# Spreading the inverse sums of a softmax: four fp32 products, or a turn to 8 rows and two rounded products

### Which function is being tuned?

```python
scores = (einsum('bhqd,bkhd->bhqk', q_nope, k_nope) + einsum('bhqr,bkr->bhqk', q_rope, k_rope)) * scale
scores = where(good[:, None, :, :], scores, NEG)
attn = softmax(scores, axis=-1)
out = einsum('bhqk,bkhd->bqhd', attn, v).reshape(b, lq, H * HD)
return out @ W_o
```

### What was edited?

The reciprocal is followed by two steps on VectorE that split it into a rounded high part and a rounded remainder, eight columns `r_parts` for the four heads. TensorE turns them to 8 rows in the half bank that the spread used, VectorE copies the rows to `r_rows`, and two products over 8 partitions, with a constant matrix `r_heads` of zeros and ones that picks the high and the low row of each head, spread them. `r_heads` is made once, before the loop. The turn of a quad is issued one turn of the loop earlier than its spread. `spread_r` moves into an arena shared with other stages; nothing else in it changes.

```diff
@@ TensorE
             def spread_inverse2(p):
+                pe.wait_ge(sem("attn2_r_rows_ready"), p + 1)
+                for j in range(2):
+                    ins = pe.matmul(ps[:, 6, T + j * P:T + (j + 1) * P],
+                                    r_heads[:, 2 * j:2 * j + 2, :].rearrange("p e c -> p (e c)"), r_rows[:, p % 2, :],
+                                    start=True, stop=True)
+                ins.then_inc(sem("attn2_r_spread"), 1)
+
+            def turn_inverse2(p):
                 pe.wait_ge(sem("attn2_r_ready"), p + 1)
                 if p == 0:
                     pe.wait_ge(sem("q_fill_read"), ALL_FILLS.index(("rope", 1, 6)) + 1)
                 else:
-                    pe.wait_ge(sem("attn2_oT_ready"), p)
-                for h in range(4):
-                    e, j = h % 2, h // 2
-                    ins = pe.matmul(ps[e * KVC:(e + 1) * KVC, 6, T + j * P:T + (j + 1) * P],
-                                    ersum[:, p % 4, h:h + 1].to_broadcast([P, KVC]), ident[:, :], start=True, stop=True)
-                ins.then_inc(sem("attn2_r_spread"), 1)
+                    pe.wait_ge(sem("attn2_r_moved"), p)
+                pe.transpose(ps[0:8, 6, T:T + P], r_parts[:, p % 4, :].bitcast(F32), ident[:, :]
+                             ).then_inc(sem("attn2_r_turned"), 1)
...
                             ins = pe.transpose(ps[:, 4 + h // 2, j * P:(j + 1) * P], E[p % 4][:, h, c * P:(c + 1) * P],
                                                ident[:, :])
                     ins.then_inc(sem("attn_e_turned"), 1)
+                    turn_inverse2(p)
@@ VectorE
             move_xnT("attn2")
+            ch.do(V.tensor_tensor(r_heads, ident[0:8, 0:4].unsqueeze(2).to_broadcast([8, 4, KVC]),
+                                  ident[0:8, 4:8].unsqueeze(2).to_broadcast([8, 4, KVC]), ALU.add))
...
                     dve.wait_ge(sem("attn_e_ready"), p + 1)
                     if p >= 4:
-                        dve.wait_ge(sem("attn2_r_spread"), p - 3)
-                    V.reciprocal(ersum[:, p % 4, :], esum[:, p % 4, :]).then_inc(sem("attn2_r_ready"), 1)
+                        dve.wait_ge(sem("attn2_r_turned"), p - 3)
+                    ch.do(V.reciprocal(ersum[:, p % 4, :], esum[:, p % 4, :]))
+                    ch.sync()
+                    ch.do(V.tensor_copy(r_parts[:, p % 4, 0:4], ersum[:, p % 4, :]))
+                    ch.sync()
+                    V.tensor_tensor(r_parts[:, p % 4, 4:8], ersum[:, p % 4, :], r_parts[:, p % 4, 0:4].bitcast(F32),
+                                    ALU.subtract).then_inc(sem("attn2_r_ready"), 1)
                 p = i - 3
...
                                     spread_r[p % 2][:, :], ALU.mult).then_inc(sem("attn2_oT_ready"), 1)
                 p = i - 2
+                if 0 <= p < QUADS:
+                    dve.wait_ge(sem("attn2_r_turned"), p + 1)
+                    if p >= 2:
+                        dve.wait_ge(sem("attn2_r_spread"), p - 1)
+                    V.tensor_copy(r_rows[:, p % 2, :], ps[0:8, 6, T:T + P]).then_inc(sem("attn2_r_rows_ready"), 1)
```

More of the change, by code:

```diff
@@ L220, in build @@
         q_hi, q_lo = rounded([P, 4, 2, S], at=0), rounded([P, 4, 2, S])
+        r_heads, r_rows, r_parts = rounded([8, 4, KVC], at=30 * 1024), rounded([8, 2, P]), rounded([P, 4, 8])
         small = arena("small", 16 * 1024)
@@ L235, in build @@
         o3T = [small([P, P]) for _ in range(2)]
+        spread_r = [small([P, T], at=9 * 1024 if j == 0 else None) for j in range(2)]
         k3 = [small([P, S], at=0 if j == 0 else None) for j in range(2)]
@@ L292, in build @@
         esum, ersum = (sb(n, [P, 4, 4]) for n in ("esum", "ersum"))
-        spread_r = [sb(f"spread_r{j}", [P, T]) for j in range(2)]
         own_rows = sb("own_rows", [P, 4])
```

### Where does the old version spend its time?

How to read it: one execution, slowest core, us unless ns; L and a number is a source line. 1 busy time by engine, 2 the same in 40 slices (tenths; PEclk the granted TensorE clock), 3 DMA queues, 4 the chain that set the end, 5 groups by cost and what they waited for, 6 DMA issues and landing times.

```text
span 347.8 us, 5312 instructions; the slowest of 8 cores (344.9 to 347.8 us)
## 1 busy us (share of the span) xinstructions
PE 290.0 (83%) x1882; PEld 227.3 (65%) x1882; DVE 213.9 (62%) x552; ACT 160.3 (46%) x334; POOL 137.6 (40%) x96
## 2 busy tenths in 40 slices
PE   0146689889977799999883999999898897899996
PEld 0022465579946686776573799998584675478885
DVE  3948966859758625243485887777697596353121
ACT  0465647245212455634760355554332556176742
POOL 2001426008310532500290488886322810049980
PEclk9999858999999889999995699999999999999999
DMA  6999844344300000000063165447228000287500
GB/s 172 228 291 342 289 140 134 96 151 119 109 0 2 0 0 2 0 3 1 3 181 90 44 184 184 139 116 206 102 73 290 2 0 2 93 270 256 199 2 15
DMA packets 13566, 39.38 MB, mean 113 GB/s; under 512 B 2603, under 2 KB 4139, under 8 KB 13323
## 3 DMA queue, kind: packets, MB, share of 16 engines
q1 hardware_dynamic: 13539, 39.04, 36.5%
HBM read 38.90 MB, written 0.13 MB: 112 GB/s over the span
## 4 chain that ended last, share of the span: by engine, by line
PE 55%; DVE 18%; issue 3%; ACT 3%; POOL 2%; DVEq 0%; POOLq 0%
PE ps L948 14%; PE ps L960 7%; PE ps L1207 6%; PE ps L1223 4%; PE ps L1048 4%; PE ps L1092 2%; PE ps L1081 2%; PE ps L1067 2%; DVE h_hi L1644 2%; PE ps L1131 2%; DVE ps L1640 2%; DVE small L1638 1%; PE ps L1029 1%; PE ps L1050 1%; PE ps L801 1%
## 5 line engine op out<-in xcount | busy, mean ns | idle before, releaser
L422 POOL TENSOR_TENSOR rounded<-raw,rounded 128x768 fp32r<-128x768 f32 (+1 forms) x43 | 74.7, 1750 | 52.2 <-ACT rounded L494 52.1
L948 PE MATMUL ps<-x_hi,rounded 128*128 128x256 f32 x312 | 52.6, 291 | 0.5 <-ACT x_hi L512 0.5
L415 POOL TENSOR_TENSOR rstd<-rtmp,neghalf 128x2 f32<-128x2 f32 (+1 forms) x10 | 7.4, 738 | 105.2 <-DVE rtmp L1263 81.7
L948 PEld LDWEIGHTS ps<-x_hi,rounded 128*128 128x128 f32 x312 | 43.6, 195 | 1.1 <-DVE x_hi L1315 0.7
L494 ACT CAST rounded<-raw 128x768 fp32r<-128x768 f32 (+1 forms) x43 | 33.6, 794 | 18.8 <-PE ps L960 18.5
L960 PE MATMUL ps<-rounded,h_hi 128*128 128x256 f32 x172 | 30.3, 300 | 4.5 <-DVE h_hi L1644 4.3
L598 ACT ACTIVATE small<-ps 128x256 f32<-128x256 f32 x43 | 16.5, 384 | 34.0 <-PE ps L948 33.9
L948 PE MATMUL ps<-x_lo,rounded 128*128 128x256 f32 x156 | 31.9, 287 | 0.0
L960 PEld LDWEIGHTS ps<-rounded,h_hi 128*128 128x128 f32 x172 | 24.6, 200 | 7.7 <-DVE h_hi L1644 7.5
L1638 DVE TENSOR_TENSOR small<-ps,small 128x256 f32<-128x256 f32 x43 | 18.1, 420 | 18.0 <-ACT small L598 9.7
L772 PE MATMUL ps<-zero,ident 128*128 128x512 bf16 x110 | 26.6, 398 | 0.0
(11 more groups left out here) (310 smaller groups left out, 618.3 us busy)
## 6 DMA issues: line engine op xcount, KB each, us to landing
raw<-in_moe_w SPq DMA_DIRECT2D x35, 384.0 KB, 3.8
big<-in_moe_w SPq DMA_DIRECT2D x10, 768.0 KB, 7.5
raw<-in_moe_w SPq DMA_DIRECT2D x6, 768.0 KB, 7.4
big<-in_Wo SPq DMA_DIRECT2D x1, 2048.0 KB, 16.1
raw<-in_moe_w SPq DMA_DIRECT2D x8, 256.0 KB, 2.7
big<-in_WuqT SPq DMA_DIRECT2D x1, 768.0 KB, 12.3
big<-in_w1T SPq DMA_DIRECT2D x1, 704.0 KB, 8.0
big<-in_w3T SPq DMA_DIRECT2D x1, 704.0 KB, 11.7
```

The lines of the kernel that those rows point to most:

```text
L422: G.tensor_tensor(w_lo[n % SPLIT][:, 0:width], raw[:, n % RAW, 0:width], w_hi[n % SPLIT][:, 0:width].bitcast(F32), ALU.subtract).then_inc( ...
L948: ins = pe.matmul(ps[:, c % GU, j * T:(j + 1) * T], w[j][:, k, :], v[:, k, :], start=(i == 0), stop=(i == len(passes) - 1))
```

### How fast was the old version?

| what | us |
|---|---|
| three runs | 352.16, 353.55, 364.64 (median 353.55) |
| the profiled execution | 349.56 |
| its span on the slowest core | 347.8 |
| TensorE busy in the span | 290.0 (83%) |
| VectorE busy | 213.9 (62%) |
| ScalarE busy | 160.3 (46%) |
| the loop of the second attention | about 118 to 169.5 us from the start of the span |

### What happened to the run time?

Change in run time: +1.8%.

The changed kernel takes 359.38 us (median of 4 runs, 357.32 to 363.55) against 352.9 us (4 runs, 352.16 to 364.64). The ratio is 1.0181, with an interval of 1.0115 to 1.0247. It leaves out executions in which cores of one die ran in a slower state, such as the longest of each kernel. So the changed kernel is slower, outside the range that was predicted; whether by more than 2%, the interval leaves open. The profiled execution took 357.32 us; its slowest core spans 355.5 us, where the kernel before had 347.8.

What follows compares the result with a forecast made beforehand. TensorE was taken to set the pace in the second attention's loop. Saving 2.3 us there and giving back about 1.4 us through VectorE left 0.9 us saved: 352.5 us, range 349.5 to 355.5 us.

Steps and rivals of the forecast that it cites:

- a saving of 0.9 us: Whole kernel: 2.3 us saved on TensorE less about 1.4 us given back through VectorE, 0.3% of the kernel.
- what the two steps cost: VectorE behind each quad's reciprocal: two small steps, about 0.4 us with waits, from 0.18 us for one such step.
- the clock: TensorE behind its longer waits in the second attention's loop: the prediction has no term for a slower clock.
- The gain: TensorE, each quad: one turn and two rounded products, about 0.3 us against 0.59; 2.3 us saved over eight quads.
- The hand-offs: Second attention's loop: copy hidden from the sixth turn on; three turns before lose 0.6, 0.2 and 0.6 us, about 1.4.
- The strongest way to a slower kernel: Turn, copy and spread exposed in every quad: TensorE waits about 0.6 us each, 2.5 us more, 356 us; no separate chance.

### Why was the prediction wrong?

It forecast 352.5 us, from a saving of 0.9 us; the kernel took 359.38 us against 352.9, a ratio of 1.0181.

**The main cause.** The two new steps on VectorE that split the reciprocals into a high and a low part, a cast and a subtraction of four columns, wait for GpSimd. The loop treats eight quads (four heads and 128 queries each). In turn 4 VectorE reads a filled bank of queries, which releases two additions of 1.24 us on GpSimd, and then comes to the two steps for quad 3. They took 1.19 us each instead of 0.17 and 0.16, each ending with one of GpSimd's additions. TensorE's wait before its next product (the spread of quad 2) grew from 0.75 to 3.18 us, its granted clock fell from 1.00 to 0.50 at the end of that wait, and the stretch from the row extremes of quad 4 (VectorE's first work on its scores) to those of quad 5 grew from 6.29 to 10.55 us: 4.26 of the 5.37 us by which the whole loop grew. With the steps made before the read of the bank, in that turn alone and with all work the same, the stretch was 6.44 us and the kernel took 1.0038 of the time before. With the two steps alone added to the kernel before, the kernel took 1.0133 of it; with the whole change except the two steps, 0.9998.

The Trainium skill, SBUF — State Buffer, section Who interferes with whom, says that GpSimd shares one pair of ports with VectorE, that a cast within SBUF can contend for it, that an operation with two SBUF inputs contends with a GpSimd instruction that reads SBUF, and that the one issued later blocks until the first has finished. The traces agree: 1.19 us for both kinds beside GpSimd, 0.18 us for a reciprocal beside it, and 0.27 us for the cast that reads from PSUM.

**The step that failed: what the two steps cost.** The prediction priced them at about 0.4 us with the waits between them, from the reciprocal of 0.18 us, a row of VectorE with four columns. That is right for six quads of eight. In turn 4, where TensorE waited for VectorE, they took 2.4 us from the end of the reciprocal to the end of the second step, 2 us more than forecast. The prediction named only VectorE's rows of that turn. In the trace before, GpSimd's two additions start at 139.05 us, 0.11 us after the start of the reciprocal, just where the new steps were to stand (core 1 before):

```profile
139.05 2.50 POOL L452 TENSOR_TENSOR big<-big 64x512 f32<-64x512 f32 x2 [6.40 <-DVE big L1680]
```

A reciprocal was the wrong stand-in: with two more reciprocals in place of the cast and the subtraction the stretch grew by 0.42 us, which is just the 0.4 us that was forecast, and the kernel took 1.0031 of the time before. The trace before even had the right rows, in a later stage in which GpSimd makes six subtractions in a row (core 1 before, the POOL line and the three of VectorE from its timeline):

```profile
172.38 10.76 POOL L422 TENSOR_TENSOR rounded<-raw,rounded 128x768 fp32r<-128x768 f32 x6
...
179.87 1.54 DVE L1608 TENSOR_SCALAR rt<-rt 128x2 f32<-128x2 f32 x1
181.45 0.17 DVE L1610 RECIPROCAL rt<-rt 128x2 f32<-128x2 f32 x1
...
185.02 0.17 DVE L1623 TENSOR_SCALAR act<-act 128x16 f32<-128x16 f32 x1
```

An operation of VectorE on two columns takes 1.54 us while GpSimd works, a reciprocal of two columns beside the same work 0.17 us, and an operation of the same kind as the first, on 16 columns, 0.17 us once GpSimd is done at 183.14 us. These rows write other tiles than the two new steps do, so it isn't their tile that makes the steps wait.

**The term that was missing: the clock.** The prediction counted a longer wait of TensorE as its length only, and put the clock behind it at nothing, without a reason. With 20 products of zeros on TensorE in that wait the clock stayed at 1.00, and the loop was 57.51 us instead of 59.42 although those products ran past the end of the wait. Taken from the end of the wait on (core 1), the fallen clock costs 2.0 us up to the next row extremes and 0.9 us in the following stretch. So of the 5.06 us by which the two stretches grew, somewhat over half is the clock, and the rest the wait.

**The gain was mis-sized.** What TensorE saves by one turn and two rounded products in place of four fp32 products was put at 0.3 us a quad, 2.3 us in all. The two rounded products take 0.36 us together, 0.18 us each for 128 columns, where 0.06 to 0.12 each was assumed from products of 256 columns at 0.12 us. With the turn (0.11 us) this is 0.47 us against 0.59: 0.12 us a quad, 1 us in all.

**The hand-offs were placed rightly, in the main.** The prediction held that the turn, the copy and the spread would be hidden from the sixth turn of the loop on and exposed in three turns before, by 0.6, 0.2 and 0.6 us. With the collision of turn 4 taken away by the reordering, TensorE of core 1 waited 0.74 us before the first of these spreads, where it hadn't waited before, and 0.72 and 1.01 us before the other two instead of 0.63 and 0.75: later by 0.7, 0.1 and 0.3 us. From the next spread on no wait stood before it. The strongest way to a slower kernel that was named, this chain exposed in every quad, didn't come about: the stretches from quad 6 on are shorter than before (5.55 against 5.65 us, 14.16 against 14.46), and with the two steps left out the whole loop is 53.70 us against 54.05. The danger was named in the wrong place. And even without the collision the saving of 0.9 us wasn't there: the reordered kernel's loop took 54.20 us.

**What stays open.** The loop explains 5.4 of the 6.5 us between the medians. Part of the rest may be the other turn in which the two steps meet GpSimd, turn 1. They take about 1.2 us each there too, on all eight cores, but on seven of them little can be seen of it: TensorE waits about 2 us for the low parts of the queries from GpSimd there anyway, and the median stretch from quad 1 to 2 is 6.47 against 6.25 us. On the eighth, the slowest core of the profiled execution, VectorE made the row extremes of quad 2 directly behind the two steps, TensorE waited 2.15 us before its first spread with the clock at 0.50 behind it, and the loop took 62.15 us against a median of 59.42. The reordered kernel, which leaves turn 1 as it is, shows the same on one core of its profiled execution: a loop of 57.41 us against a median of 54.20, and a span of 354.0 us where the other seven cores span 346.5 to 350.7. So turn 1 can set the time of an execution by one core. How often it does wasn't measured, nor was the order changed in turn 1 too.

### What carries over to other kernels?

Before adding a small operation to VectorE, look at what GpSimd does at that moment: here a cast and an operation with two inputs in SBUF cost nearly as much as GpSimd's instruction in flight (1.19 against 1.24 us) for four columns, while a reciprocal (0.18 us) and a cast that reads from PSUM (0.27 us) cost the same as ever. Put such steps before the one that releases GpSimd. Making them first in one turn took 10.55 us back to 6.44. And price a new wait of TensorE with the clock behind it: here a wait of 3.18 us brought 2.9 us of slower products, and one of 1.18 us none.

### What did the runs show of the hardware?

- A cast and a subtraction of four columns within SBUF were held by GpSimd: 1.19 us against 0.17 and 0.16. The second, which had to wait for the first, started in GpSimd's next addition: the first ended with one addition, the second with the next.
- In a later stage of the kernel before, an operation on two columns (TENSOR_SCALAR) took 1.54 us beside GpSimd's subtractions, against 0.17 us for one on 16 columns after them. Reciprocals beside GpSimd's work took 0.17 and 0.18 us.
- A product of rounded numbers over 8 partitions and 128 columns took 0.18 us at full clock, half as long again as one over 128 partitions and 256 columns in a series (0.12 us). Why wasn't tried.
- After a wait of 0.75 us of TensorE in turn 5 the granted clock stayed at 1.00; with a wait of 3.18 us in the same place it was 0.50 for 6.5 us (core 1), from shortly before the end of the wait on.
